# Loops that begin elsewhere, and an output buffer that TensorE transposes one stage later

## The chip, the cores and the metric

The kernel runs on one core of a Trainium2 chip. The metric is the device time of one execution in microseconds (us); smaller is better. Each time is a median over executions, and the profiled execution is one more of them, taken with a trace. The core has five engines with instruction streams of their own, which meet through semaphores: TensorE (PE; its weight loads are PEld), VectorE (DVE), ScalarE (ACT), GpSimd (POOL) and SyncE (SP, which issues the transfers).

## The reference, cut to what matters

```python
# x: (16, 192, 32, 32): 16 images, 192 channels, 32 x 32 = 1024 tokens
x = x + conv_block(group_norm(x))                  # all images, before anything below
t = to_tokens(x)                                   # (16, 1024, 192)
h = layer_norm(t)
q, k, v, g = split(h @ W_qkvg + b_qkvg)
weights = softmax(q @ k.T * scale)
gw = softmax(g @ W_gp); gw = gw @ gw.T
weights = weights * (gw is among the 204 largest of its row)
t = t + (weights / (weights.sum(-1) + 1e-8) @ v) @ W_proj + b_proj
h = layer_norm(t)
m = top 2 of 4 of softmax(h @ gate_w + gate_b), normed to sum 1
t = t + sum over e of m[:, e] * (gelu(h @ w1[e] + b1[e]) @ w2[e] + b2[e])
x = from_tokens(t)                                 # back to channels by tokens
```

Below, the last line but one is "the experts" and the last line "the output": a transposition of the sum, 1024 tokens by 192 channels, to channels by tokens.

## The kernel before

The conv block of all images runs first, to about 305 us of the trace. Then the images go through one at a time. One image's 1024 tokens are 8 tiles of 128. `t2` [128, 8, 192] holds the tokens after attention, and the experts add to it in place (line 1589), so that it ends as the output in tokens-major form.

One **turn** for image i (with f = i-1) has three stages on every engine:

- *the norms* (`tokens_and_gates(i, f)`): TensorE transposes the normed tokens of f into `X2` for the experts, and those of i into `X1` for attention (`second_norm_T` and line 479, one line in the trace). ACT makes the fp16 high parts (line 861), DVE the low parts (line 1289). Then come the router, the query, key and value products and the gates.
- *the experts* of f (`experts`): 8 units of 6 hidden tiles, up products in lines 485 to 489, GELU on ACT (line 944), split into high and low parts by ACT and POOL, down products in lines 627 to 632, and DVE's gated sum of each tile of 128 tokens from PSUM banks 6 and 7 (line 1589). Between these sums DVE searches, for image i, the threshold that keeps 204 weights of each row: it counts four tiles itself in a round (line 1485, the first round is `first_counts`) and ACT counts the other four (line 929). The last step is a branch (`exact_rows`, an `If` on DVE) that is taken for few images.
- *attention* of i (`attention`): exponentials on ACT (line 974), masking on DVE (line 1605), transposes of the weights on TensorE (line 673), high parts on ACT (line 982), low parts on DVE (line 1613), the value products (lines 685 to 687), and the division with the sum into `t2` (line 1625). The first scores are computed during the experts.

**The seam** is where the experts of f end and attention of i begins. Before, it also carries the output of f: TensorE transposes `t2` in four halves into PSUM banks 4 to 7 (`outputs`, line 652), ACT copies the four halves to `o_main` and `rem` (lines 963 and 965), and SP stores them. The transposed weights use the same banks, so TensorE waits for all four copies (`out_copied`) before the first of them.

The order on each engine is written out by hand: an engine runs its instructions as they stand in the program, and a wait at the head of its queue holds all behind it. Nothing is scheduled by a planner. TensorE, DVE, ACT and POOL each run a hardware loop (`Fori(1, LAST)`, images 1 to 14) whose body is one turn; the turn of image 15 stands behind the loop a second time. So a turn is joined to the next by a backward jump, 13 times on each engine. Line 734 is the jump of TensorE, 1663 that of DVE, 1010 that of ACT. All of them stand behind attention, ahead of the norms.

Of the kernel before, what the change touches and what calls it, by code (L numbers as in the profile page):

```python
# [8 lines left out]
ALU = mybir.AluOpType  # L9
# [48 lines left out]
ACT_TILES = TILES // 2  # L58

# [35 lines left out]
def build(nc, x_in, consts, cW1, cb1, cW2, cb2, alpha, beta, Wqkvg, bqkvg, Wproj, bproj, Wgp,  # L95
# [6 lines left out]
    with ctx:  # L102
# [44 lines left out]
        t2 = sb("t2", [128, TILES, CH])  # L147
        xn = sb("xn", [128, TILES, 256])
# [159 lines left out]
        def _(sp):  # L308
# [36 lines left out]
            with sp.Fori(1, images) as i:  # L345
                sp.wait_ge(s.tok_done, 4 * i)
                load_image(i)
                load_conv_result(i)
                store_image(i - 1, i)
# [5 lines left out]
        def _(pe):  # L355
# [183 lines left out]
            def tokens_and_gates(i, f):  # L539

                for m in range(2):
                    pe.wait_ge(s.tok_copied, 4 * i + 2 * m + 2)
                    if f is not None:
                        second_norm_T(f, m)
                    pe.wait_ge(s.xn_ready, 2 * i + m + 1)
                    if f is not None and m == 1:
                        pe.wait_ge(s.t2_ready, TILES * (f + 1))
                    for half in (2 * m, 2 * m + 1):
                        transposed(xn, s.xt_done, 4, half, 0)
# [96 lines left out]
            def outputs(f, halves):  # L646

                for half in halves:
                    c = slice(0, 128) if half % 2 == 0 else slice(REM, CH)
                    pe.wait_ge(s.y_acc, 4 * (UNITS * (f + 1) - 1 + half // 2))  # L650
                    for k in range(4):
                        last = nc.tensor.transpose(PS[:, 4 + half, k * 128:(k + 1) * 128], t2[:, 4 * (half // 2) + k, c], ident)
                    last.then_inc(s.ot_done, 1)
# [10 lines left out]
            def attention(i, f, following):  # L664
# [26 lines left out]
                if f is not None:  # L691
                    outputs(f, range(0, 2))
                scores(i, 2)
                if f is not None:
                    outputs(f, range(2, 4))
                    pe.wait_ge(s.out_copied, 4 * f + 2)
                pe.wait_ge(s.v_lo_done, 4 * (i + 1))
                for n in range(TILES):
                    weights_T(n)
                    if n == 0 and f is not None:  # L700
                        pe.wait_ge(s.out_copied, 4 * (f + 1))
                    if n + 3 < TILES:
# [17 lines left out]
            def turn(i, following):  # L720
# [18 lines left out]
            router(LAST)  # L739
            experts(LAST, 0, None)  # L740
# [4 lines left out]
        def _(act):  # L745
# [122 lines left out]
            def tokens_and_gates(i, f):  # L868
# [82 lines left out]
            def experts(f, early, search_image):  # L951
                for k in range(early, STEPS):
# [4 lines left out]
            def outputs(f):  # L957
                act.wait_ge(s.out_stored, 32 * f + 32)
                for half in range(4):
# [8 lines left out]
            def attention(i, f, following):  # L968
# [18 lines left out]
                if f is not None:  # L987
                    outputs(f)
# [16 lines left out]
            def turn(i, following):  # L1005
                tokens_and_gates(i, i - 1)
                experts(i - 1, EARLY, i)
# [8 lines left out]
            outputs(LAST)  # L1016
# [73 lines left out]
        def _(dve):  # L1090
# [484 lines left out]
            def experts(f, search_image):  # L1575

                slots = search_slots(search_image) if search_image is not None else [([[]] * 4, [])] * UNITS
                if search_image is not None:
                    first_counts()
                for u in range(UNITS):  # L1580
# [4 lines left out]
                    for k in range(4):  # L1585
# [3 lines left out]
                        v.scalar_tensor_tensor(t2[:, n, :], ps[:, 0:CH], mg[:, n, e:e + 1], t2[:, n, :], ALU.mult,  # L1589
# [18 lines left out]
            def attention(i, f, following):  # L1608
# [49 lines left out]
            def turn(i, following):  # L1658
                tokens_and_gates(i, i - 1)
                experts(i - 1, i)  # L1660
                attention(i, i - 1, following)

            with dve.Fori(1, LAST) as i:
                turn(i, True)
            turn(LAST, False)
# [4 lines left out]
            router_weights(LAST)  # L1670
            experts(LAST, None)
# [22 lines left out]
```

## Time and profile before

| what | us |
|---|---|
| median of 3 executions | 3513.54 (3513.13 to 3514.76) |
| the profiled execution | 3508.87 |
| its span (first to last instruction) | 3507.0 |
| TensorE busy | 2944.9 (84%) |
| VectorE busy | 2528.4 (72%) |
| ScalarE busy | 1938.9 (55%) |
| GpSimd busy | 1165.3 (33%) |
| mean granted TensorE clock | 0.932 of full speed |

### The profile page before, as it was taken

The page shows a single profiled execution, that of the slowest core. Times are in us where ns is not written, and L with a number is a line of the kernel's source. Part 1 is how long each engine was busy: PE and PEld are TensorE (multiplying, and loading weights), DVE is VectorE, ACT ScalarE, POOL GpSimd, SP SyncE. Part 2 cuts the span into 40 slices and gives each one's busy share as a digit, 9 for nine tenths or more (in the row PEclk, how much of TensorE's full clock was granted, in tenths as well). Part 3 has the DMA queues.
Part 4 walks back from the last instruction along what each step waited for, and adds up shares of the span by engine and source line. Part 5 has one row for each costly group of instructions (what it writes and reads, how often), then busy time and mean ns, then how long its engine had stood idle before and what let it go on. Part 6 is the DMA issues. An engine that isn't in the chain of part 4 may idle for free.

```text
span 3507.0 us, 66609 instructions
## 1 busy us (share of the span) xinstructions
PE 2944.9 (84%) x23376; PEld 2083.2 (59%) x23376; DVE 2528.4 (72%) x5877; ACT 1938.9 (55%) x3323; POOL 1165.3 (33%) x986
## 2 busy tenths in 40 slices
PE   1544898969989898989789898898989899898989
PEld 1423565746656566666556666565756666565667
DVE  5558687776868777686777768686777768677761
ACT  5142755628365563837456383745647384655644
POOL 0010433505243251524325152433515242342514
PEclk9667999989999999999999899999999999999999
DMA  8100000000000000000000000000000000000000
GB/s 211 32 19 1 1 20 2 1 20 1 20 2 20 2 1 20 1 21 1 20 2 1 20 1 20 1 20 2 1 21 1 21 1 20 2 19 2 1 10 10
DMA packets 26231, 52.40 MB, mean 15 GB/s; under 512 B 11506, under 2 KB 15250, under 8 KB 25811
## 3 DMA queue, kind: packets, MB, share of 16 engines
q1 hardware_dynamic: 15056, 40.16, 4.2%
q10 hardware_dynamic: 10754, 7.00, 0.9%
q8 instruction: 219, 3.59, 0.4%
q14 instruction: 202, 1.65, 0.1%
HBM read 33.78 MB, written 13.37 MB: 13 GB/s over the span
## 4 chain that ended last, share of the span: by engine, by line
issue 45%; PE 24%; DVE 12%; POOL 10%; DVEq 6%; ACT 2%; ACTq 1%; DMA 1%; POOLq 0%; SPq 0%
DVEq L1095 5%; POOL h_lo L1045 5%; DVE scr L1485 5%; PE PS L632 3%; PE PS L631 3%; PE PS L630 3%; PE PS L485 2%; PE PS L487 2%; PE PS L486 2%; PE PS L488 2%; PE PS L489 2%; DVE t L1589 2%; POOL rstd L1040 2%; POOL t L1053 1%; POOL V L1057 1%
## 5 line engine op out<-in xcount | busy, mean ns | idle before, releaser
L1045 POOL TENSOR_TENSOR h_lo<-h,h_hi 128x512 f16<-128x512 f32 x768 | 940.8, 1258 | 794.9 <-ACT h_hi L937 794.9
L630 PE MATMUL PS<-W2hl,h_hi 128*128 128x192 f16 x3072 | 755.7, 246 | 0.0
L631 PE MATMUL PS<-W2hl,h_hi 128*128 128x192 f16 x3072 | 755.7, 246 | 0.0
L632 PE MATMUL PS<-W2hl,h_lo 128*128 128x192 f16 x3072 | 755.7, 246 | 0.0
L944 ACT ACTIVATE h<-PS,b_col 128x512 f32<-128x512 f32 x768 | 532.7, 696 | 346.5 <-PE PS L489 344.0
L1485 DVE TENSOR_SCALAR_CACHE_REDUCE scr<-gw,PS 128x1024 f16<-128x1024 f32 x384 | 490.4, 1277 | 16.7 <-ACT gw L913 6.3
L1589 DVE SCALAR_TENSOR_TENSOR t<-PS,mg,t 128x192 f32<-128x192 f32 x512 | 208.4, 414 | 386.3 <-PE PS L632 333.9
L937 ACT CAST h_hi<-h 128x512 f16<-128x512 f32 x768 | 463.4, 623 | 0.0
L1040 POOL TENSOR_TENSOR rstd<-rstd,half_exp 128x4 f32<-128x4 f32 x64 | 66.4, 1038 | 929.5 <-DVE rstd L1299 929.5
L485 PE MATMUL PS<-X,W1hi 128*128 128x512 f16 x768 | 292.0, 380 | 50.4 <-ACT h L944 28.0
L982 ACT CAST WT<-PS 128x512 f16<-128x512 f32 x256 | 137.7, 589 | 343.4 <-PE PS L673 343.0
L630 PEld LDWEIGHTS PS<-W2hl,h_hi 128*128 128x128 f16 x3072 | 300.7, 98 | 15.0
L929 ACT ACTIVATE scr<-gw,nthr 128x1024 f16<-128x1024 f32 x256 | 295.3, 1154 | 14.5 <-DVE nthr L1494 8.3
L631 PEld LDWEIGHTS PS<-W2hl,h_hi 128*128 128x128 f16 x3072 | 300.6, 98 | 0.0
L632 PEld LDWEIGHTS PS<-W2hl,h_lo 128*128 128x128 f16 x3072 | 300.6, 98 | 0.0
L486 PE MATMUL PS<-X,W1lo 128*128 128x512 f16 x768 | 291.6, 380 | 0.0
L487 PE MATMUL PS<-X,W1hi 128*128 128x512 f16 x768 | 291.6, 380 | 0.0
L488 PE MATMUL PS<-X,W1st 128*128 128x512 f16 x768 | 291.5, 380 | 0.0
L489 PE MATMUL PS<-X,W1st 128*128 128x512 f16 x768 | 291.3, 379 | 0.0
L685 PE MATMUL PS<-V,WT 128*128 128x192 f16 x1024 | 252.1, 246 | 32.1 <-issue 28.8
L687 PE MATMUL PS<-V,WT 128*128 128x192 f16 x1024 | 251.9, 246 | 0.0
L686 PE MATMUL PS<-V,WT 128*128 128x192 f16 x1024 | 251.8, 246 | 0.0
(360 smaller groups left out, 6085.4 us busy)
## 6 DMA issues: line engine op xcount, KB each, us to landing
x_main<-x SPq DMA_DIRECT2D x16, 512.0 KB, 5.0
out<-o_main SPq DMA_DIRECT2D x16, 512.0 KB, 2.9
gw<-x SPq DMA_DIRECT2D x8, 768.0 KB, 7.3
rem<-x SPq DMA_DIRECT2D x16, 256.0 KB, 4.8
out<-rem SPq DMA_DIRECT2D x16, 256.0 KB, 3.5
E<-x SPq DMA_DIRECT2D x4, 768.0 KB, 8.3
X<-x SPq DMA_DIRECT2D x4, 768.0 KB, 8.8
h_lo<-L_ffn_w ACTq DMA_DIRECT2D x2, 576.0 KB, 7.1
```

What stands on the lines that cost most here:

```text
L485: mm(o, lh, rh, start=True, stop=False)
L486: mm(o, ll, rh, start=False, stop=False)
L487: mm(o, lh, rl, start=False, stop=False)
L488: mm(o, lr, rr, start=False, stop=False)
L489: return mm(o, both_rests, rr2, start=False, stop=True)
L630: mm(o, h_hi[:, u % 2, j, tok], W2hl[:, e * HT + j, 0:CH], start=False, stop=False)
L631: mm(o, h_hi[:, u % 2, j, tok], W2hl[:, e * HT + j, CH:2 * CH], start=False, stop=False)
L632: last = mm(o, h_lo[:, u % 2, j, tok], W2hl[:, e * HT + j, 0:CH], start=False, stop=j == HT - 1)
L937: nc.scalar.copy(h_hi[:, u % 2, j, :], h32[:, k % 4, :]).then_inc(s.h_hi_done, 1)
L944: a(h32[:, k % 4, :], bank(up_bank(k)), ACT.Gelu, bias=b1_col[:, e * HT + j:e * HT + j + 1], scale=1.0 / (S_X * S_W)).then_inc(s.h_act, 1)
L1045: g.tensor_tensor(h_lo[:, u % 2, j, :], h32[:, k % 4, :], h_hi[:, u % 2, j, :], ALU.subtract).then_inc(s.h_lo_done, 1)
L1485: settled(v.tensor_scalar(junk[0], gw[:, n, :], thr[:, n:n + 1], None, ALU.is_ge, ALU.add, accum_out=cnt[:, n:n + 1]))
```

## The change

It has two parts.

**A buffer of its own for the experts' sum.** `y`, as large as `t2`, takes the sum: the first expert reads `t2` and writes `y`, the others add to `y`. TensorE transposes `y` and no longer `t2`. Attention of i may then write `t2` while the output of f is still in `y`, and the output moves: its first two halves are transposed behind attention of i, the other two within the norms of image i+1 (`tokens_and_gates(i + 1, i, i - 1)`), behind the first transposes of `X2`. ACT copies two halves ahead of the `X2` high parts of each pair. At the seam TensorE now waits only until the experts' last sum is done. SP's stores lag two images behind, and it loads two images ahead of its loop.

**Loops that begin elsewhere.** A loop's body still is one turn, but begins at another point of it: TensorE's behind the norms and gates, at the experts; DVE's behind `first_counts`, just ahead of the first sum of the experts, with a wait there until `y` has been transposed; ACT's within the experts, behind hidden step 18 of 48 (`TURN`). POOL's loop stays.

```diff
@@ PE
-            def tokens_and_gates(i, f):
+            def tokens_and_gates(i, f, older=None):
                 for m in range(2):
                     pe.wait_ge(s.tok_copied, 4 * i + 2 * m + 2)
                     if f is not None:
                         second_norm_T(f, m)
+                    if older is not None and m == 0:
+                        pe.wait_ge(s.t2_ready, TILES * (f + 1))
+                        outputs(older, range(2, 4))
                     pe.wait_ge(s.xn_ready, 2 * i + m + 1)
+                    if older is not None:
+                        pe.wait_ge(s.out_copied, 4 * older + 2 * m + 2)
...
-                        last = nc.tensor.transpose(PS[:, 4 + half, k * 128:(k + 1) * 128], t2[:, 4 * (half // 2) + k, c], ident)
+                        last = nc.tensor.transpose(PS[:, 4 + half, k * 128:(k + 1) * 128], y[:, 4 * (half // 2) + k, c], ident)
...
                 pe.wait_ge(s.bad_ready, i + 1)
-                if f is not None:
-                    outputs(f, range(0, 2))
                 scores(i, 2)
-                if f is not None:
-                    outputs(f, range(2, 4))
-                    pe.wait_ge(s.out_copied, 4 * f + 2)
                 pe.wait_ge(s.v_lo_done, 4 * (i + 1))
                 for n in range(TILES):
                     weights_T(n)
                     if n == 0 and f is not None:
-                        pe.wait_ge(s.out_copied, 4 * (f + 1))
+                        pe.wait_ge(s.y_acc, 4 * UNITS * (f + 1))
...
-                tokens_and_gates(i, i - 1)
                 experts(i - 1, EARLY, gates_done, first_scores)
-                attention(i, i - 1, following)
-
+            tokens_and_gates(1, 0)
             with pe.Fori(1, LAST) as i:
-                turn(i, True)
-            turn(LAST, False)
+                experts_and_scores(i)
+                attention(i, i - 1, True)
+                outputs(i - 1, range(0, 2))
+                tokens_and_gates(i + 1, i, i - 1)
+            experts_and_scores(LAST)
+            attention(LAST, LAST - 1, False)
+            outputs(LAST - 1, range(0, 2))
+            pe.wait_ge(s.t2_ready, TILES * (LAST + 1))
+            outputs(LAST - 1, range(2, 4))
...
@@ ACT
                 for halves in (range(0, 2), range(2, 4)):
+                    if older is not None:
+                        outputs(older, halves)
                     if f is not None:
                         high_parts(X2, s.x2t_done, s.x2t_hi, f, 0, halves)
...
                 exps(0)
                 exps(1)
-                if f is not None:
-                    outputs(f)
                 for n in range(TILES):
                     high_weights(n)
...
+            tokens_and_gates(1, 0)
+            experts(0, EARLY, 1, TURN)
             with act.Fori(1, LAST) as i:
-                turn(i, True)
-            turn(LAST, False)
+                experts(i - 1, TURN, i)
+                attention(i, i - 1, True)
+                tokens_and_gates(i + 1, i, i - 1)
+                experts(i, EARLY, i + 1, TURN)
...
@@ DVE
-                if search_image is not None:
-                    first_counts()
                 for u in range(UNITS):
...
-                        v.scalar_tensor_tensor(t2[:, n, :], ps[:, 0:CH], mg[:, n, e:e + 1], t2[:, n, :], ALU.mult,
+                        v.scalar_tensor_tensor(y[:, n, :], ps[:, 0:CH], mg[:, n, e:e + 1], (t2 if e == 0 else y)[:, n, :], ALU.mult,
...
-                        if n == 1 and f is not None:
-                            dve.wait_ge(s.ot_done, 4 * i)
                         attended(n - 1)
...
+            tokens_and_gates(1, 0)
+            first_counts()
+            with dve.Fori(1, LAST) as i:
                 experts(i - 1, i)
-                attention(i, i - 1, following)
-
-            with dve.Fori(1, LAST) as i:
-                turn(i, True)
-            turn(LAST, False)
+                attention(i, i - 1, True)
+                tokens_and_gates(i + 1, i)
+                first_counts()
+                dve.wait_ge(s.ot_done, 4 * i)
+            experts(LAST - 1, LAST)
...
```

In the listings below a row is an instruction: line, operation, output<-inputs and shape. Lines of the changed kernel are higher by some 10 to 20 (652 became 668, 673 became 689, 485 to 489 became 496 to 500, 479 became 490, 1589 became 1607).

TensorE at the seam, before, from the last down product of the experts to the first scores behind the first transposed weights:

```order
L632 MATMUL PS<-W2hl,h_lo 128x192
L650 ISA
L652 MATMUL PS<-cst,t2 128x128 x8
L485 MATMUL PS<-X1,Q 128x512
...
L489 MATMUL PS<-X1,Q 128x512
L650 REGISTER_ALU
L652 MATMUL PS<-cst,t2 128x128 x8
L696 ISA
L673 MATMUL PS<-cst,E 128x128 x8
L485 MATMUL PS<-X1,Q 128x512
```

The same stretch now:

```order
L648 MATMUL PS<-W2hl,h_lo 128x192
L673 ISA
L496 MATMUL PS<-X1,Q 128x512
...
L500 MATMUL PS<-X1,Q 128x512
L708 REGISTER_ALU
L689 MATMUL PS<-cst,E 128x128 x8
L712 REGISTER_ALU
L673 REGISTER_ALU
L496 MATMUL PS<-X1,Q 128x512
```

The sixteen transposes of the output are gone from the seam. On TensorE they stand now between attention's last value product and the norms, and the loop's jump, which was here, is gone:

```order
L703 MATMUL PS<-V,WT 128x192
L666 ISA
L668 MATMUL PS<-cst,y 128x128 x8
L553 REGISTER_ALU
L518 ISA
L490 MATMUL PS<-cst,xn 128x128 x8
L666 REGISTER_ALU
L668 MATMUL PS<-cst,y 128x128 x8
L559 ISA
L561 ISA
L490 MATMUL PS<-cst,xn 128x128 x8
```

Two batches of eight transposes lie around the first eight of the norms. On ACT the seam was this before (a wait is named in brackets):

```order
L974 ACT_TABLE_LOAD [waits negm_ready]
L974 ACTIVATE E,esum<-PS,negm 128x1024 [waits v_lo_done]
L974 ACTIVATE E,esum<-PS,negm 128x1024 [waits negm_ready]
L958 ISA
L963 COPY o_main<-PS 128x512 [waits ot_done,out_stored]
L965 COPY rem<-PS 64x512 [waits ot_done]
L963 COPY o_main<-PS 128x512 [waits ot_done]
L965 COPY rem<-PS 64x512 [waits ot_done]
L981 ISA
L982 CAST WT<-PS 128x512 [waits wt_done]
```

and is now:

```order
L990 ISA [waits v_lo_done]
L994 ACT_TABLE_LOAD
L994 ACTIVATE E,esum<-PS,negm 128x1024 [waits negm_ready]
L990 REGISTER_ALU
L994 ACTIVATE E,esum<-PS,negm 128x1024 [waits negm_ready]
L1001 ISA
L1002 CAST WT<-PS 128x512 [waits wt_done]
```

The four copies between the second exponential and the first high part are gone. On DVE the jump stood between the statistics of the last attended tile and the norms:

```order
L1625 SCALAR_TENSOR_TENSOR t<-PS,rden,t 128x192 [waits av_done]
L1628 BN_STATS st<-t 128x6 [waits t2_ready]
L1663 REGISTER_ALU
L1663 COMPARE_AND_BRANCH
L1296 BN_AGGR mv<-st 128x2 x4
L1299 TENSOR_SCALAR rstd<-mv 128x4
```

and stands now between the four counts of `first_counts` and the first four sums of the experts:

```order
L1505 TENSOR_SCALAR scr,PS<-gw,PS 128x1024 [waits gw_ready]
L1505 TENSOR_SCALAR scr,PS<-gw,PS 128x1024 x3
L1676 REGISTER_ALU [waits ot_done]
L1676 COMPARE_AND_BRANCH
L1607 SCALAR_TENSOR_TENSOR y<-PS,mg,t 128x192 [waits f2_done] x4
```

What has moved is the jump alone: counts and sums keep their order.

## Rows read from the trace of the kernel before

**Rows 1.** List of waits: engine, line, releaser: us in total, times, longest.

```profile
PE PS L479 <- DVE xn L1308: 142.6, 49, 6.5
...
DVE mv L1296 <- issue: 45.0, 15, 3.6
...
PE PS L673 <- ACT rem L965: 40.7, 15, 2.9
```

**Rows 2.** Timeline of a seam, ACT: start, us, engine, line, operation, [idle before <-releaser].

```profile
1527.70 1.11 ACT L974 ACTIVATE E<-PS,negm 128x1024 f32<-128x1024 f32 x1 [5.67 <-DVE negm L1601]
...
1528.80 0.58 ACT L963 COPY o_main<-PS 128x512 f32<-128x512 f32 x1
...
1531.23 1.07 ACT L982 CAST WT<-PS 128x512 f16<-128x512 f32 x2
```

**Rows 3.** The same seam on DVE.

```profile
1524.35 0.74 DVE L1589 SCALAR_TENSOR_TENSOR t<-PS,mg,t 128x192 f32<-128x192 f32 x2 [3.82 <-issue]
1525.01 1.28 DVE L1605 SCALAR_TENSOR_TENSOR E<-gw,kth,E 128x1024 f32<-128x1024 f32 x1
...
1529.09 0.15 DVE L1601 TENSOR_SCALAR negm<-mx 128x1 f32<-128x1 f32 x1
1531.84 1.29 DVE L1613 TENSOR_TENSOR WT<-PS,WT 128x512 f16<-128x512 f32 x2 [2.60 <-ACT WT L982]
```

**Rows 4.** The same seam on TensorE.

```profile
1526.15 1.04 PE L652 MATMUL PS<-cst,t 128*128 128x128 f32 x8
1530.04 1.09 PE L673 MATMUL PS<-cst,E 128*128 128x128 f32 x8 [2.85 <-ACT rem L965]
```

**Rows 5.** Timeline of the norms behind a jump (image 7), all engines.

```profile
1572.46 0.36 DVE L1628 BATCH_NORM_STATS2 st<-t 128x6 f32<-128x192 f32 x1
...
1575.73 1.07 ACT L861 CAST X<-PS 128x512 f16<-128x512 f32 x2 [2.71 <-issue]
1576.08 0.38 DVE L1296 BATCH_NORM_AGGREGATE mv<-st 128x2 f32<-128x6 f32 x4 [3.26 <-issue]
...
1579.71 3.68 PE L479 MATMUL PS<-cst,xn 128*128 128x128 f32 x16 [6.31 <-DVE xn L1308]
...
1587.55 0.61 PE L485 MATMUL PS<-X,Ahi 128*128 128x512 f16 x1
```

**Rows 6.** The norms of image 15, which stand behind the loop: no jump taken.

```profile
3191.01 0.36 DVE L1628 BATCH_NORM_STATS2 st<-t 128x6 f32<-128x192 f32 x1
...
3191.61 0.38 DVE L1296 BATCH_NORM_AGGREGATE mv<-st 128x2 f32<-128x6 f32 x4 [0.24 <-issue]
...
3202.89 0.61 PE L485 MATMUL PS<-X,Ahi 128*128 128x512 f16 x1
```

**Rows 7.** First sums of the experts on DVE, and TensorE's third tile of down products.

```profile
1428.45 0.74 DVE L1589 SCALAR_TENSOR_TENSOR t<-PS,mg,t 128x192 f32<-128x192 f32 x2 [0.17 <-issue]
...
1428.92 0.26 PE L627 MATMUL PS<-cst 128*128 128x192 f16 x1 [0.43 <-DVE t L1589]
```

**Rows 8.** The stretches that hold the other new jumps: TensorE, then ACT.

```profile
1420.87 0.39 PE L485 MATMUL PS<-X,W1hi 128*128 128x512 f16 x1 [1.49 <-ACT gw L913]
...
1446.09 0.69 ACT L944 ACTIVATE h<-PS,b_col 128x512 f32<-128x512 f32 x1 [0.61 <-PE PS L489]
```

**Rows 9.** Windows behind two seams, and of rows 7 and 8: window, length, TensorE busy, granted clock, DMA share, GB/s.

```profile
1128.10:1134.10 6.00, 5.88 (x30) 0.72 0.61 181
...
1530.00:1536.00 6.00, 5.84 (x48) 1.00 0.63 184
...
1418.10:1434.00 15.90, 13.98 (x111) 1.00 0.00 2
```

**Rows 10.** Chain that ended last: start, us, what; attention of two images, then a sum.

```profile
1117.38 50.60 issue
...
1318.64 48.87 issue
...
1428.45 0.43 DVE t L1589
```

More of the change, by code:

```diff
@@ L58 @@
 ACT_TILES = TILES // 2
+TURN = 3 * HT
 C_ID, C_UP, C_GRP, C_HM, C_P4, C_LT, C_UT, C_IOTA = 0, 128, 640, 736, 740, 744, 760, 776
@@ L147, in build @@
         t2 = sb("t2", [128, TILES, CH])
+        y = sb("y", [128, TILES, CH])
         xn = sb("xn", [128, TILES, 256])
@@ L344, in _, with load_next @@
             sp.dma_start(b2_two[1:2, :], b2_low).then_inc(s.b2_moved, 16)
-            with sp.Fori(1, images) as i:
+            def load_next(i):
                 sp.wait_ge(s.tok_done, 4 * i)
@@ L348, in _ @@
                 load_conv_result(i)
-                store_image(i - 1, i)
+            load_next(1)
+            load_next(2)
+            with sp.Fori(3, images) as i:
+                store_image(i - 3, i - 2)
+                load_next(i)
+            store_image(LAST - 2, LAST - 1)
+            store_image(LAST - 1, LAST)
             store_image(LAST, images)
@@ L718, in _, with experts_and_scores @@
             attention(0, None, True)
-            def turn(i, following):
+            def experts_and_scores(i):
                 def gates_done():
@@ L739, in _ @@
             router(LAST)
+            pe.wait_ge(s.out_copied, 4 * LAST)
             experts(LAST, 0, None)
@@ L866, in tokens, with tokens_and_gates @@
                     nc.scalar.copy(t[:, 2 * g:2 * g + 2, :].rearrange("p k c -> p (k c)"), bank(g, 2 * CH)).then_inc(s.tok_copied, 1)
-            def tokens_and_gates(i, f):
+            def tokens_and_gates(i, f, older=None):
                 for halves in (range(0, 2), range(2, 4)):
+                    if older is not None:
+                        outputs(older, halves)
                     if f is not None:
@@ L949, in expert_step, with experts @@
                     high_hidden(f, k)
-            def experts(f, early, search_image):
-                for k in range(early, STEPS):
+            def experts(f, early, search_image, to=STEPS):
+                for k in range(early, to):
                     expert_step(f, k)
@@ L955, in experts, with outputs @@
                         count_round(search_image, k // HT - 1)
-            def outputs(f):
+            def outputs(f, halves):
                 act.wait_ge(s.out_stored, 32 * f + 32)
-                for half in range(4):
+                for half in halves:
                     act.wait_ge(s.ot_done, 4 * f + half + 1)
@@ L1003, in _ @@
             attention(0, None, True)
-            def turn(i, following):
-                tokens_and_gates(i, i - 1)
-                experts(i - 1, EARLY, i)
-                attention(i, i - 1, following)
+            tokens_and_gates(1, 0)
+            experts(0, EARLY, 1, TURN)
             with act.Fori(1, LAST) as i:
-                turn(i, True)
-            turn(LAST, False)
+                experts(i - 1, TURN, i)
+                attention(i, i - 1, True)
+                tokens_and_gates(i + 1, i, i - 1)
+                experts(i, EARLY, i + 1, TURN)
+            experts(LAST - 1, TURN, LAST)
+            attention(LAST, LAST - 1, False)
+            outputs(LAST - 1, range(4))
             high_parts(X2, s.x2t_done, s.x2t_hi, LAST, 0)
@@ L1015, in _ @@
             experts(LAST, 0, None)
-            outputs(LAST)
+            outputs(LAST, range(4))
         @block.gpsimd
@@ L1656, in _ @@
             attention(0, None, True)
-            def turn(i, following):
-                tokens_and_gates(i, i - 1)
+            tokens_and_gates(1, 0)
+            first_counts()
+            with dve.Fori(1, LAST) as i:
                 experts(i - 1, i)
-                attention(i, i - 1, following)
-            with dve.Fori(1, LAST) as i:
-                turn(i, True)
-            turn(LAST, False)
+                attention(i, i - 1, True)
[3 more added lines that the diff above has]
+            experts(LAST - 1, LAST)
+            attention(LAST, LAST - 1, False)
             second_variance(1)
@@ L1670, in _ @@
             router_weights(LAST)
+            dve.wait_ge(s.ot_done, 4 * LAST)
             experts(LAST, None)
```

## The prediction

> **What bounds the kernel now.** I read the list of waits first, for what is late once in every turn, and then three stretches of one turn in the timeline: the seam, the norms, and the first down products. TensorE is the engine that is nearly always busy, and within the experts it has no idle time to give. So a turn gets shorter only where TensorE waits. The list shows two such places: 142.6 us before the transposes of the norms (line 479), which wait for DVE, and 40.7 us before the first transposed weights (line 673), 15 times, which wait for ACT's copies of the output [rows 1]. A third entry explains part of the first: DVE itself stands for 45.0 us before line 1296, 15 times, with nothing to wait for [rows 1]. That is the place behind its loop jump.
>
> At the seam the reader is to see who is late last. DVE leaves its branch at 1524.35 and masks tile 0 by 1526.29 [rows 3]. TensorE could transpose the first weights then, but does so at 1530.04, behind 2.85 us of idle time [rows 4], as ACT has the four output copies between its second exponential, which ends at 1528.81, and its first high part at 1531.23 [rows 2]. DVE's low parts wait for that high part for another 2.60 us [rows 3].
>
> In the norms the reader is to compare two images. Behind a jump, DVE stands for 3.26 us between lines 1628 and 1296, and ACT for 2.71 us [rows 5]. For image 15, whose norms follow the loop without a jump, DVE stands for 0.24 us [rows 6].
>
> **The change part by part.** Durations are those of the profiled execution, 3508.87 us, which lies 4.67 us under the median of the runs shown. I apply the differences to the median.
>
> *The seam.* Sixteen transposes (two batches of eight, 1.04 us each [rows 4]) and four copies (some 0.58 us each [rows 2]) leave it. With no output in the banks, the first weights can be transposed at about 1526.35 and are done by 1527.45, before the second exponential ends. The high part then starts at 1528.81 in place of 1531.23: 2.42 us. What is late next is that exponential, which waits for DVE's maximum (5.67 us of idle time before it [rows 2]), and DVE, whose next maximum is ready at 1529.24 [rows 3], just ahead of the low parts, which could begin at about 1529.4. So the whole 2.42 us goes through, with nothing further behind it. Images 1 to 15 have such a seam: 15 x 2.42 = **-36.3 us**. Below, the bound is 2.2 us if DVE is a little late: -33.
>
> *DVE's jump out of the norms.* The two images are a measurement of it. From the end of line 1628 to the first query product it takes 1587.55 - 1572.82 = 14.73 us with a jump [rows 5] and 3202.89 - 3191.37 = 11.52 us without [rows 6]; the difference is 3.21 us. There all other engines jump or don't as DVE does, so it prices all their jumps together. 13 jumps: 13 x 3.21 = **-41.7 us**.
>
> *DVE's jump at its new place.* It now stands behind the four first counts and ahead of the first sum. In the trace this sum follows the counts with 0.17 us of a gap, and TensorE's third tile of down products starts only when it is done, 0.43 us late [rows 7]; the two banks that hold the results are both full until then. The chain that ended last goes through this very sum [rows 10]. So DVE is the late one here, and each us that it loses is lost to TensorE, which has no idle time behind this place. The price of a jump on DVE: (45.0 - 2 x 0.24) / 13 = 3.42 us [rows 1, 6], less the gap of 0.17 us: 3.25 us. Each count ends with a drain, so the jump can't start under it. 13 x 3.25 = **+42.3 us**. The bounds are 0 (the jump is fetched ahead, as the 0.24 us of the fall-through would have it) and 3.82 us, the longest row of a branch on DVE [rows 3], x 13 = 50. I take the value of the jump itself. DVE's jump is thus moved from one exposed place to another, and the two cancel.
>
> That row bears on a rule. DVE stands for 3.26 us behind the taken jump and 0.24 us where it falls through [rows 5, 6]. The Trainium skill, "Runtime: NRT & Kernel Launch", section "Instruction fetch mechanics", says that a taken branch whose target lies outside the two pages held must fetch the target by DMA before going on; by it a jump costs the same wherever it stands, which speaks against the gain that moving it might bring, and the trace agrees.
>
> *The jumps of TensorE and ACT.* TensorE's now stands before the first up products of the loop, where it waits 1.49 us for ACT anyway [rows 8]. Its price is unknown as no row shows it alone; bounds are 0 and DVE's 3.42 us. I take 0: TensorE would resume at most some 2 us late, and the third tile is late by DVE's 3.25 us in any case, which covers it. ACT's now stands behind a count, ahead of a GELU that waits 0.61 us for TensorE [rows 8]. At 2.71 us [rows 5] it makes that GELU some 2 us late; TensorE fills four banks with up products before it needs that GELU's bank back, and that covers it. Without that cover it would be 2.1 x 13 = 27 us. I take 0.
>
> *The output in the norms.* TensorE's 2 x 1.04 us lie in its idle 6.31 us [rows 5]: cost 0. ACT's four copies, 2.35 us, come ahead of the high parts of `X2`. Before, ACT stood for 2.71 us behind its jump [rows 5]; that time is now free for two of them, and the other two come while DVE still norms the next tiles. By my count of the new order the last high parts come at most 0.4 us late. 14 x 0.2 = **+2.8 us**, with bounds 0 and 14 x 2.35 = 33.
>
> *The rest.* `y` has the shape of `t2`, so the sums cost the same. DVE's wait for the output's transposes in attention goes, the one at its new loop end is long met. SP's stores and loads lie beside the experts, which don't wait for them. The outputs of image 14 behind the loop wait for nothing that is late. 0 each.
>
> *The granted clock.* Behind some seams TensorE's clock is granted in full, behind others not: 1.00 in 5 of 15 windows, as at 1530.00, 0.72 to 0.73 in 8, as at 1128.10 [rows 9], less in 2. A drop costs 50.60 - 48.87 = 1.73 us [rows 10]. The seam's idle time shrinks, so half of the ten drops may go: -8.7 us. But 3.25 us of new idle time come into the first down products; half of 13 drops: +11.2 us. Net **+2.5 us**; the bounds are -17 and +22.
>
> Sum: -36.3 - 41.7 + 42.3 + 2.8 + 2.5 = -30.4 us, so 3513.54 - 30.4 = **3483 us**. Its own range is 3460 (the clock's better bound, no cost in the norms) to 3500 (a jump of 3.82 us, 2.2 us at the seam, 0.4 us in the norms, some clock).
>
> **The rivals.**
>
> *DVE's jump costs nothing at its new place* (the target is held already, or the code comes in while a count runs). For it: the sums of the first unit and the code behind the jump are the same instructions as before. Against it: each count is drained, and every taken jump of the trace shows its full price. Then 3483 - 42.3 = **3441 us**. Chance 0.10. The Trainium skill, "Advanced Engine Details and Errata", section "Control Flow Timing", gives about 108 ns for compare-and-branch; by that page alone the new place would cost 13 x 0.108 = 1.4 us (an estimate), and the time would be near 3442. The row of 3.26 us [rows 5] differs from it, and decides.
>
> *The idle time of the new place drops the clock in every turn, and the seams keep their drops.* For it: 2.85 us of idle time at the seam [rows 4] come ahead of a drop ten times in fifteen. Against it: 1.49 us in the same stretch as the new place [rows 8] leave the clock at 1.00 there [rows 9]. The clock term is then 13 x 1.73 = 22.5 in place of 2.5: **3503 us**. Chance 0.13; a third of it lies within 0.2% of before, as with a price of 2.2 us per drop it is 3509.
>
> *Slower: the output lands on the path of the norms.* Copies and transposes come in ahead of work that DVE and TensorE wait for: if the second two copies wait for TensorE's second batch, and that batch for the attended tokens, all of it delays the last high parts, and the queries with them. Price: 4 x 0.58 + 2 x 1.04 = 4.4 us in place of 0.2, x 14 = 59: **3542 us**. It ends above before from (3513.5 - 3483) / 14 = 2.2 us of delay per turn. For it: ACT's slack in the norms is thin by my count. Against it: TensorE is idle there for 6.31 us, and ACT waits for it. Chance 0.12.
>
> **How the numbers follow.** The forecast has 0.65, the rivals 0.10, 0.13 and 0.12. About 0.2%, 7 us, is what a measurement of this kernel can tell from no change, so faster begins below 3506.5. Faster: 0.65 + 0.10 + 0.09 - 0.02 for the forecast's upper tail = 0.82. Within: 0.04 + 0.02 = 0.06. Slower: 0.12. The range leaves out the slower rival and a little more: 3440 to 3509.
>
> **What would show it.** At the seam, line 1002's first cast right behind the second exponential, and the first transposed weights right behind the masking of tile 0. In the norms, DVE's row behind line 1628's counterpart with some 0.2 us of idle time, and 11.5 us from there to the first query product. At the experts, DVE's first sum with some 3.4 us of "issue" before it, and TensorE's third tile with some 3.5 us. A turn is then some 2 us shorter. The prediction is wrong if that first sum shows no gap, if the norms take over 12.5 us, or if the seam's gain turns up as new idle time before the first value products.

## The result, and the profile after

The changed kernel takes **3468.23 us** (median of 4 executions, 3467.28 to 3468.72) beside 3513.34 us of the kernel before: ratio 0.9876, 95% interval 0.9864 to 0.9889, faster by 1.2%, 45 us. The forecast was 3483 us, 30 us less, with a range of 3440 to 3509. The profiled executions differ by 41.3 us in their spans (3507.0 and 3465.7); most of the rest is that the profiled execution of before lay 4.5 us under its median.

Each turn, cut at five points of the trace, shows where the time went. The table gives means in us over eleven of the images 2 to 14; images 2 and 7 take the branch `exact_rows` at the seam, "the exact path", and are left out. *Norms*: last value product of attention to first query product. *Gates*: from there to the first tile of down products. *Two tiles*: to the third tile. *Experts*: to the start of the last tile. *Seam*: to the first value product. *Values*: to the last.

| kernel | norms | gates | two tiles | experts | seam | values | turn |
|---|---|---|---|---|---|---|---|
| before | 17.50 | 37.37 | 3.74 | 92.64 | 12.61 | 36.75 | 200.59 |
| changed | 14.08 | 39.78 | 4.08 | 92.64 | 10.27 | 36.91 | 197.76 |
| difference | -3.42 | +2.41 | +0.34 | 0.00 | -2.34 | +0.16 | -2.83 |

At the seam of image 6, the one of [rows 2 to 4], the timeline of the changed kernel has on TensorE, ACT and DVE (start, us, engine, line, operation, idle before it and its releaser):

```profile
1510.73 1.06 PE L689 MATMUL PS<-cst,E 128*128 128x128 f32 x8 [0.88 <-DVE E L1623]
1513.25 0.39 PE L496 MATMUL PS<-X,Q 128*128 128x512 f16 x1 [1.46 <-ACT E L994]
...
1511.99 1.11 ACT L994 ACTIVATE E<-PS,negm 128x1024 f32<-128x1024 f32 x1 [6.89 <-DVE negm L1619]
...
1513.09 1.06 ACT L1002 CAST WT<-PS 128x512 f16<-128x512 f32 x2
...
1513.70 1.29 DVE L1631 TENSOR_TENSOR WT<-PS,WT 128x512 f16<-128x512 f32 x2 [0.17 <-ACT WT L1002]
```

The first weights are transposed right behind the masking, ACT's high part follows its second exponential at once, and DVE waits 0.17 us for it in place of 2.60 [rows 3]. DVE's second maximum ended 0.17 us before that, so it is nearly late next, as forecast.

In the norms of image 7 (compare [rows 5]), on DVE, TensorE and ACT:

```profile
1554.61 0.36 DVE L1646 BATCH_NORM_STATS2 st<-t 128x6 f32<-128x192 f32 x1
1555.05 0.38 DVE L1316 BATCH_NORM_AGGREGATE mv<-st 128x2 f32<-128x6 f32 x4
...
1555.24 1.04 PE L668 MATMUL PS<-cst,y 128*128 128x128 f32 x8
1558.64 1.09 PE L490 MATMUL PS<-cst,xn 128*128 128x128 f32 x8 [2.37 <-DVE xn L1328]
...
1566.40 0.61 PE L496 MATMUL PS<-X,Ahi 128*128 128x512 f16 x1
...
1555.07 0.59 ACT L983 COPY o_main<-PS 128x512 f32<-128x512 f32 x1
...
1559.33 1.07 ACT L879 CAST X<-PS 128x512 f16<-128x512 f32 x2 [1.97 <-PE PS L490]
```

DVE runs from one statistic into the next. From the end of line 1646 to the first query product it takes 11.43 us, where image 15 of before took 11.52 [rows 6]. ACT still stands for 1.97 us waiting for TensorE after two copies, and TensorE for 2.37 us after the second batch of transposes: the output costs the norms nothing.

At the first down products of image 6 (compare [rows 7]; the last row is TensorE's first up product behind its jump, [rows 8] in before):

```profile
1412.85 0.74 DVE L1607 SCALAR_TENSOR_TENSOR y<-PS,mg,t 128x192 f32<-128x192 f32 x2 [3.31 <-PE PS L648]
...
1413.33 0.26 PE L643 MATMUL PS<-cst 128*128 128x192 f16 x1 [1.12 <-DVE y L1607]
...
1402.91 0.38 PE L496 MATMUL PS<-X,W1hi 128*128 128x512 f16 x1 [2.26 <-ACT gw L933]
```

and TensorE's six us behind that jump (window, length, busy time, granted clock, DMA share, GB/s):

```profile
1402.90:1408.90 6.00, 5.99 (x20) 0.72 0.02 5
```

DVE stands for 3.31 us; the releaser named had long been done, the chain below has the true one. TensorE's jump costs 2.26 - 1.49 = 0.77 us more idle time than [rows 8]. Then its up products run at a granted clock of 0.72, where it was 1.00 in [rows 9]: part of the window at the lower level, 1.2 GHz. In all 13 turns with a taken jump there that is so, in none of before. Yet the third tile still waits for DVE, 1.12 us here and 0.78 in the mean of the eleven images. The chain that ended last, in the same place, goes through DVE's jump (start, us, what):

```profile
1409.70 0.07 DVEq L1676
1409.77 2.95 issue
...
1412.85 0.43 DVE y L1607
...
1413.33 0.26 PE PS L643
```

### The profile page after: what moved, and what is told of

Its sections match the earlier page's. It is cut to its first block, busy times and chain, and to the rows that moved or that the text cites. A ratio compares the mean times of both kernels' runs of the same rounds, so it can differ in the third digit from the quotient of the medians.

```text
span 3465.7 us, 66695 instructions
## 1 busy us (share of the span) xinstructions
PE 2954.4 (85%) x23376; PEld 2074.8 (60%) x23376; DVE 2524.8 (73%) x5877; ACT 1934.9 (56%) x3323; POOL 1168.4 (34%) x986
## 3 DMA queue, kind: packets, MB, share of 16 engines
q14 instruction: 201, 1.65, 0.2%
## 4 chain that ended last, share of the span: by engine, by line
issue 42%; PE 26%; DVE 13%; POOL 10%; DVEq 6%; ACT 2%; ACTq 1%; DMA 1%; POOLq 0%; SPq 0%
DVEq L1115 5%; DVE scr L1505 4%; POOL h_lo L1065 4%; PE PS L648 3%; PE PS L647 3%; PE PS L646 3%; PE PS L496 2%; PE PS L497 2%; PE PS L498 2%; PE PS L500 2%; PE PS L499 2%; DVE y L1607 2%; POOL rstd L1060 2%; POOL t L1073 1%; POOL V L1077 1%
## 5 line engine op out<-in xcount | busy, mean ns | idle before, releaser
L496 PE MATMUL PS<-X,W1hi 128*128 128x512 f16 x768 | 296.5, 386 | 63.0 <-ACT h L964 28.0
L994 ACT ACTIVATE E<-PS,negm 128x1024 f32<-128x1024 f32 x128 | 144.3, 1127 | 347.2 <-DVE negm L1619 347.1
L1607 DVE SCALAR_TENSOR_TENSOR y<-PS,mg,y 128x192 f32<-128x192 f32 x384 | 156.5, 414 | 223.7 <-PE PS L648 179.6
L499 PE MATMUL PS<-X,W1st 128*128 128x512 f16 x768 | 297.7, 388 | 0.0
L498 PE MATMUL PS<-X,W1hi 128*128 128x512 f16 x768 | 297.6, 388 | 0.0
L500 PE MATMUL PS<-X,W1st 128*128 128x512 f16 x768 | 296.6, 386 | 0.0
L701 PE MATMUL PS<-V,WT 128*128 128x192 f16 x1024 | 252.2, 246 | 35.1 <-issue 31.7
L703 PE MATMUL PS<-V,WT 128*128 128x192 f16 x1024 | 251.9, 246 | 0.0
```

Of the source, the lines that this page charges most:

```text
L496: mm(o, lh, rh, start=True, stop=False)
L498: mm(o, lh, rl, start=False, stop=False)
L499: mm(o, lr, rr, start=False, stop=False)
L500: return mm(o, both_rests, rr2, start=False, stop=True)
```

## The experiments

All are versions of the changed kernel or of the one before; `...` marks lines left out of an edit. Times are medians; "before" is measured beside each on the same chip (3511.97 to 3513.95 us). The first four ask whether DVE's jump sets the third tile's time alone, and whether each part of the change brings what its term says.

**DVE's jump moved on by one unit.**

```diff
...
+            experts(0, 1, range(0, 1))
             with dve.Fori(1, LAST) as i:
-                experts(i - 1, i)
+                experts(i - 1, i, range(1, UNITS))
                 attention(i, i - 1, True)
                 tokens_and_gates(i + 1, i)
                 first_counts()
                 dve.wait_ge(s.ot_done, 4 * i)
+                experts(i, i + 1, range(0, 1))
...
```

> The changed kernel with DVE's jump moved on by one unit: from ahead of the experts' first sum to behind the search step of unit 0, where DVE stands for 5.87 us before the first sum of unit 1 in the changed kernel's trace. TensorE's jump stays. Theory A (the two jumps lie side by side: TensorE reaches the third tile of down products late by its own jump, 0.77 us, and by up products at a lower clock behind it, 1.84 us, so that taking DVE's 3.1 us away uncovers them): only TensorE's idle time ahead of the third tile goes, some 0.9 us a turn, 13 x 0.9 = 12: about 3456 us. Theory B (DVE's jump alone sets the end there, as the prediction's sum has it): 13 x 3.1 = 40 us less, about 3428 us.

Measured: 3469.93 us, ratio 0.9879 (0.9862 to 0.9895), no gain over 3468. Theory B falls: 40 us are not there. Theory A's 12 us do come at the third tile, and are lost again. "Two tiles" falls from 4.08 to 3.14 us, 13 x 0.94 = 12. But the experts take 92.99 in place of 92.64 us, as DVE now stands for some 0.47 us in unit 4 in each turn (the first row is of the list of waits, as in [rows 1]), and the granted clock falls behind 14 of 15 seams, where the changed kernel has 9 (the second row is the six us behind the seam of image 6, which ran at 1.00 in the changed kernel):

```profile
DVE scr L1505 <- issue: 6.6, 14, 0.5
```

```profile
1511.80:1517.80 6.00, 4.50 (x17) 0.72 0.00 0
```

**TensorE's jump moved to the end of attention.**

```diff
+            experts_and_scores(1)
+            attention(1, 0, True)
-            with pe.Fori(1, LAST) as i:
+            with pe.Fori(2, LAST) as i:
+                outputs(i - 2, range(0, 2))
+                tokens_and_gates(i, i - 1, i - 2)
                 experts_and_scores(i)
                 attention(i, i - 1, True)
-                outputs(i - 1, range(0, 2))
-                tokens_and_gates(i + 1, i, i - 1)
...
```

> The changed kernel with TensorE's jump moved from the experts' first up products to the end of attention, ahead of the output's first transposes, where TensorE waits for DVE. The turn of image 1 stands ahead of the loop, so TensorE jumps 12 times in place of 13. DVE's jump stays before the first sum. Theory A (only the later of the two counts, and that is DVE's): the first down products come 2.5 us earlier, the third tile does not: 3468 us, within 4. Theory B of the other kind (TensorE's lateness is the price, DVE's is hidden): 13 x 2.5 = 33 us less, about 3436 us.

Measured: 3489.3 us (0.9936, 0.9919 to 0.9952): 21 us *slower* than the changed kernel, which neither theory had. The first down products do come 2.2 us earlier (gates 37.55), and the third tile does not (two tiles 6.72): DVE's jump is what it waits for. The 21 us lie behind it: experts 93.54, values 37.67. In all 13 turns with DVE's jump TensorE now stands for 3.35 to 3.63 us ahead of the third tile, and in 8 of them the clock falls behind it; in the other five it doesn't. The first row is the timeline of image 6, one of the five, and the second the window behind that tile for image 7, one of the eight:

```profile
1423.31 0.26 PE L643 MATMUL PS<-cst 128*128 128x192 f16 x1 [3.52 <-DVE y L1611]
```

```profile
1622.40:1628.40 6.00, 6.00 (x44) 0.72 0.02 4
```

Over all turns the experts take 13 us more. Another 12 are late in the values, where the clock falls in 7 turns and in none of the changed kernel's; what sets it off there no run shows. The seams, with fewer drops, give 8 back. In the changed kernel the clock falls earlier, in up products that are not on the path, and is back at the third tile.

**Both moves together**: the two diffs above in one kernel.

> Both moves together: DVE's jump behind the search step of unit 0, TensorE's at the end of attention. Theory A (each covers the other): the third tile of down products comes 3.0 us earlier in 13 turns, from 43.8 us behind the first query product to 40.8: 39 us less, about 3429 us; the two single moves together would have given 12. Theory C (the norms then pay for TensorE's jump, as the output's transposes come late behind it and ACT's copies with them): up to 13 x 1 us of this back, 3442 us.

Measured: **3429.72 us** (0.9764, 0.9748 to 0.9780), 38.5 us less than the changed kernel, where the two moves alone cost 2 and 21. Gates and two tiles fall to 37.26 + 3.74 us, as in before; the norms rise by 0.3 us only. On DVE, the first sum now follows the counts at once, and the sum behind the jump waits for TensorE anyway:

```profile
1400.36 0.74 DVE L1611 SCALAR_TENSOR_TENSOR y<-PS,mg,t 128x192 f32<-128x192 f32 x2 [0.18 <-issue]
...
1412.22 0.42 DVE L1611 SCALAR_TENSOR_TENSOR y<-PS,mg,t 128x192 f32<-128x192 f32 x1 [6.12 <-PE PS L648]
```

So each jump covers the other: two late engines meet at the third tile, and taking one away shows the other.

**The output alone, loops as before.** `y` and the output in the norms as changed; the three loops begin at the norms, behind a written-out turn of image 1. TensorE as in the run before last, ACT and DVE likewise:

```diff
+            experts(0, 1)
+            attention(1, 0, True)
-            with dve.Fori(1, LAST) as i:
-                experts(i - 1, i)
-                attention(i, i - 1, True)
-                tokens_and_gates(i + 1, i)
+            with dve.Fori(2, LAST) as i:
+                tokens_and_gates(i, i - 1)
                 first_counts()
-                dve.wait_ge(s.ot_done, 4 * i)
+                dve.wait_ge(s.ot_done, 4 * i - 4)
+                experts(i - 1, i)
+                attention(i, i - 1, True)
...
```

> One part of the change alone: the buffer y and the output in the norms as changed, but the loops of TensorE, DVE and ACT begin where they did before, at the norms (the turn of image 1 stands ahead of the loop, so 12 jumps each). The prediction's sum: the seam gives 15 x 2.3 = 34, the norms keep their jump: 3513 - 34 = 3479 us. If ACT's jump and the four copies behind it land on the path of the norms, up to 2.4 us a turn come back: 3479 + 13 x 2.4 = 3510 us. A jump in three engines fewer would show as 3 us less.

Measured: 3501.34 us (0.9960, 0.9945 to 0.9975). The seam gave its part (10.01 in place of 12.61 us), but the norms take 19.45 us. Not by ACT: on DVE a second gap stands behind the jump's, in all 12 turns that have the jump (timeline, then its row in the list of waits):

```profile
1572.34 0.38 DVE L1321 BATCH_NORM_AGGREGATE mv<-st 128x2 f32<-128x6 f32 x4 [3.11 <-issue]
...
1574.74 0.62 DVE L1395 BATCH_NORM_STATS2 st<-t 128x6 f32<-128x192 f32 x2 [1.77 <-issue]
```

```profile
DVE st L1395 <- issue: 22.9, 13, 2.2
```

**The loops alone, output at the seam.** From the kernel before, with the three loops as changed; on TensorE:

```diff
-                tokens_and_gates(i, i - 1)
                 experts(i - 1, EARLY, gates_done, first_scores)
                 attention(i, i - 1, following)
...
+            tokens_and_gates(1, 0)
             with pe.Fori(1, LAST) as i:
                 turn(i, True)
+                tokens_and_gates(i + 1, i)
```

> The other part of the change alone: the loops of TensorE, DVE and ACT begin where the change has them, the output stays at the seam, from t2, as before. By the prediction's sum, with the stages as the changed kernel's trace has them: the norms give 13 x 3.4 = 44 and the experts' begin takes 13 x 2.9 = 37, so about 7 us less than before: 3506 us. The two parts are not additive by the run with the output alone (12 us less) and the whole (45 us less): if the surplus of 33 us lies in the norms, where ACT's jump and the four copies meet, this run gives about 3506; if it lies in the moved loops themselves, about 3480.

Measured: 3515.53 us (1.0002, 0.9992 to 1.0012): no difference. Norms 14.08 us (-3.42), gates 39.68 (+2.31), two tiles 4.90 (+1.16): what the norms give, the experts' begin takes. Not all of this is the jump. The first sum starts 8.87 us behind the first count in place of 5.85, which is 3.02; the other 0.46 is a first count that comes later. It is late in turns 5 to 12, in which the six us behind the first query product run at a granted clock of 0.51 to 0.55, where the others have over 0.7. Without it, 13 x 0.46 = 6 us, the run would lie near the 3506 expected.

**ACT's jump moved back too**, on top of both moves.

```diff
-            experts(0, EARLY, 1, TURN)
-            with act.Fori(1, LAST) as i:
-                experts(i - 1, TURN, i)
-                attention(i, i - 1, True)
-                tokens_and_gates(i + 1, i, i - 1)
-                experts(i, EARLY, i + 1, TURN)
+            experts(0, EARLY, 1)
+            attention(1, 0, True)
+            with act.Fori(2, LAST) as i:
+                tokens_and_gates(i, i - 1, i - 2)
+                experts(i - 1, EARLY, i)
+                attention(i, i - 1, True)
...
```

> Both jumps moved as in the run at 3430 us, and ACT's jump moved back to the end of attention, ahead of its output copies in the norms (12 jumps). Theory: in the run with the output alone the norms took 19.45 us in place of 17.5 because ACT does the copies behind its own jump of some 2.7 us; with DVE on time this costs more, not less: 2 to 3.4 us a turn, 12 x 2 to 12 x 3.4 = 24 to 41 us more: 3454 to 3471 us. Rival: the 19.45 us came from DVE and TensorE jumping there; then ACT's jump is covered and this gives 3430 us.

Measured: 3428.28 us (0.9761, 0.9744 to 0.9777), as without it. The theory falls, the rival holds: ACT's copies behind its jump cost nothing. At the first of them it waits for TensorE's transposes in any case:

```profile
1543.23 0.58 ACT L987 COPY o_main<-PS 128x512 f32<-128x512 f32 x1 [2.29 <-PE PS L668]
```

That left the second gap on DVE as the cause of the 19.45 us, and the next run tests it.

**The output alone, its DVE code shifted.** The run with the output alone, with this ahead of DVE's loop:

```diff
+            for _ in range(12):
+                settled(v.memset(filler[:, :], 0.0))
             with dve.Fori(2, LAST) as i:
```

> The run with the output alone, once more, with 24 more instructions on DVE (small writes to a scratch tile and their drains) ahead of its loop, so that the loop's code lies elsewhere in memory. In the earlier run DVE stood a second time in the norms, 1.77 us ahead of the second statistics (22.9 us over 13 images), waiting for nothing the profile shows, ten instructions behind its jump. Theory (it waits for code, as the loop's beginning lies across a boundary, and the four copies cost nothing): that row goes, 3501 - 23 = 3478 us. Rival (the copies and transposes in the norms cause it): 3501 us as before.

Measured: 3467.01 us (0.9874, 0.9856 to 0.9891). The gap at line 1395 is gone (image 7; 3.27 us are the jump's own):

```profile
1557.76 0.38 DVE L1321 BATCH_NORM_AGGREGATE mv<-st 128x2 f32<-128x6 f32 x4 [3.27 <-issue]
1558.22 0.17 DVE L1324 TENSOR_SCALAR rstd<-mv 128x4 f32<-128x4 f32 x1
1558.34 0.62 DVE L1395 BATCH_NORM_STATS2 st<-t 128x6 f32<-128x192 f32 x2
```

The norms take 17.43 us, as in before, and the run is 34 us faster than the same instructions 24 places earlier, 11 more than expected. Summed over all turns, the norms give 22 us of this, the gates 6, the experts and the seams 4 each, and the values take 2 back. The trace of the earlier run also speaks for a wait for code: in each of the 12 turns two packets of instructions, 8 KB each, start between 0.9 us ahead of the second gap and 0.2 us into it, as two do behind the jump itself; which engine they are for, it doesn't tell. In this placement, and with 12 jumps in place of 13, the output's move alone is worth as much as the whole change; nearly all of it lies at the seam, where the clock falls behind 5 seams in place of 10 in before.

**No jumps**: the loops of TensorE, DVE and ACT written out, from the changed kernel and from the one before.

```diff
-            with dve.Fori(1, LAST) as i:
+            for i in range(1, LAST):
...
```

> The changed kernel with the image loops of TensorE, DVE and ACT written out, turn after turn, so that none of them jumps there. It bounds what their jumps cost in any place. If the two moved jumps are hidden as the run at 3430 us suggests, this saves at most TensorE's 12 x 0.3 us in the norms and a gap of 0.37 us in unit 4: 3420 to 3428 us. If the hidden jumps still cost something that the stages don't show, it is below 3415 us. If code that is streamed once costs more than code of a loop, it is above 3435 us.

> The changed kernel with its loops written out, once more, as the measure on the same chip for the run beside it: 3422 us, within 3.

> The kernel before with the image loops of TensorE, DVE and ACT written out, so that none of them jumps at the norms; the output stays at the seam. The norms take 14.1 us in place of 17.5 in 13 turns, as for image 15: 44 us less; the experts 0.46 us less in each, 6 us: about 3463 us. Together with the changed kernel written out (3422 us) it prices the output's move by itself: some 40 us if all is additive; the prediction had 36 less 3. If the jumps' time comes back elsewhere, as in the run with the loops moved alone, it stays above 3490.

Measured: from the changed kernel 3421.77 us, again 3423.44 (0.9740, 0.9726 to 0.9753); from before 3458.11 us (0.9846, 0.9829 to 0.9864). Without jumps the loops' place has no meaning, and the output's move is worth 3458 - 3422 = 36 us. The norms take 13.97 us with the output in them and 14.01 without, so it costs nothing there. The jumps of before are worth 3512 - 3458 = 54 us, those of the changed kernel 3468 - 3422 = 46, and with two of them hidden 3430 - 3422 = 8. Some 6 us of 54 and 46 are not jumps: the experts are 0.46 us shorter per turn, of which more below.

**Idle products at the seam**, on the version without jumps.

```diff
...
+                if f is not None:
+                    for _ in range(3):
+                        mm(PS[:, 4, :], Q[:, 2, 0:128], X1[:, 0, 0:512], start=True, stop=True)
                 for n in range(TILES):
                     weights_T(n)
                     if n == 0 and f is not None:
                         pe.wait_ge(s.y_acc, 4 * UNITS * (f + 1))
+                        for _ in range(6):
+                            mm(PS[:, 6, :], Q[:, 2, 0:128], X1[:, 0, 0:512], start=True, stop=True)
...
```

> The changed kernel with its loops written out (3422 us), and at each seam nine products whose result nobody reads on TensorE, in two gaps of its idle time: three of 0.22 us ahead of the first transposed weights (0.9 us idle there), six behind them (1.46 us idle), into banks that are free. Theory (the granted clock falls behind most seams, some 1.7 us lost in 12 of 15, because TensorE is idle there): the first six us of attention run at the full clock in most turns, 12 to 20 us less, 3402 to 3410 us. Rival (the clock falls for what happens earlier or later): the same 3422 us, or some us more, as the products delay the weights.

> As the run with nine idle products at the seam (3415 us), but only the six behind the first transposed weights, none ahead of them. Theory (TensorE's idle time at the seam as a whole lowers the clock there): the three ahead are needed too, and this lies between, near 3419 us, with a lower clock behind some seams. Rival (the gap of 1.46 us behind the weights is what counts): 3415 us, with the full clock behind all seams; and if the fill had no effect, both runs give 3422.

Measured: 3415.45 us with nine (0.9728, 0.9712 to 0.9744), **3414.04 us** (0.9714, 0.9701 to 0.9727) with the six behind alone. The latter ran on the same chip as the 3423.44 for none. The clock falls behind 12 of 15 seams without them, behind 2 with them, the two images on the exact path. The six us behind the seam of image 6, without them and with the six (window, busy, granted clock):

```profile
1495.40:1501.40 6.00, 4.43 (x17) 0.72 0.00 0
```

```profile
1493.70:1499.70 6.00, 5.84 (x40) 1.00 0.00 0
```

The seam shrinks from 10.75 to 9.36 us, and 0.3 us come back in the gates and 0.15 in the values. The number of such seams also moves without a fill, from 4 to 14 in the runs above; what speaks for the fill is that both runs with it have the same two. The three products ahead of the weights are not needed: the rival holds. This is the fastest version, 2.9% under before.

## Why the prediction was right or wrong

**The seam** (-36.3, bound -33). Measured 15 x 2.34 = 35 us with what the clock did there. Right in its path and near in size, and the exponential and the next maximum are late next, as it said.

**The norms** (-41.7, and +2.8 for the copies). 13 x 3.42 = 44.5 us less: the jump's place there was worth 0.2 us more than the two images showed, and the copies cost nothing. The rival that the output lands on the path falls; with ACT's jump put back it still doesn't lie there.

**DVE's jump at its new place** (+42.3). It goes through, one for one: the third tile starts 0.47 us behind the first sum in before and in the changed kernel, and the chain shows it. The term was too large: gates and two tiles rise by 2.41 + 0.34 = 2.75 us, x 13 = 36. The step that failed is taking the whole 3.42 us less a gap of 0.17: in the trace, the first sum starts 8.82 us behind the first count in place of 5.85, 2.97 us more, and the first count 0.2 us sooner behind the first query product. "The two cancel" is borne out by the loops moved alone (1.0002), 3.42 against 3.02 us per turn, with the lower clock there making up the rest. The rival that the jump is free there falls with it.

**TensorE's and ACT's jumps** (0 each). For the sum that held, and for the reason given: TensorE's lateness is covered by DVE's. That "no row shows it alone" is not so: TensorE's branch rows at line 734 of before have a median of 3.48 us. What the text did not have is that TensorE's clock falls behind its jump, in all 13 turns (in 8 of 13 with the loops moved alone), and in no turn of a run that has no jump there. So TensorE is 2.4 us late at the first tile, and at the third it would be 1.9 us late by itself (gates and two tiles of the first experiment, 43.01, against 41.11 in before). That is near the "some 2 us" of the text, but by luck: only 0.77 us of it is idle time from the jump, and the rest the clock. DVE's 2.75 us left 0.85 us of cover. DVE's jump was not the only thing to hide; the prediction's picture, in which the third tile waits for DVE alone, would have made the first experiment 40 us faster, and it was no faster.

**The clock** (+2.5). Wrong in its parts. "Half of the ten drops may go" at the seam: one went, 9 are left. "Half of 13 drops" behind new idle time in the down products: there are none there; they lie in the up products, where they cost nothing. The rival that the clock falls in every turn had its premise met and its price wrong, as the drop came under DVE's cover. In the open, with TensorE's jump moved, drops behind the third tile did cost: 13 us for 8 of them.

The norms with the copies (-6) and DVE's jump (-6) make up the 11 us by which the spans differ from the forecast (41 against 30); both terms erred on one side.

The written-out turns are 0.46 us shorter in the experts (92.18 against 92.64). The traces show where: at four tiles of units 4 to 7, at which DVE is late. In a loop DVE works out the count that a wait is to reach with register instructions (lines 1600 and 1605) just ahead of the sum. In unit 4 of image 6 two sums stand behind 0.25 and 0.16 us of "issue" in the changed kernel and 0.15 and 0.09 written out. No run tests this by itself.

What stays open is why some seams lower the clock and others don't where nothing is added.

## What to carry to other kernels

A loop's jump took some 3 us here on each engine: 3.42 on DVE, 2.71 on ACT, 3.48 on TensorE. Moving it paid where the engine waits longer than that in any case and no other engine is late at the same point. Look where the neighbours' jumps land: two late engines that meet at one point hide each other, and here only moving both showed a gain. Test parts of a change with the code at more than one address: 24 instructions that do no work of the kernel made 34 us here. Where TensorE stands idle ahead of dense work, look at the granted clock behind it, and weigh a few products that nobody reads.

## What was not expected of the hardware

- DVE stood a second time, 1.77 us, some ten instructions behind a taken jump, in one placement of the loop and not in another shifted by 24 instructions. The Trainium skill, "Runtime: NRT & Kernel Launch", section "Instruction fetch mechanics", says that prefetch is purely sequential, and that a taken branch whose target lies outside the two pages held waits until the target's page is fetched. The 3.11 us behind this jump agree with that. These two runs and the instruction packets at the second gap fit a wait for the page behind the target as well.
- Idle time of TensorE can be paid for twice, once as it stands and once by a lower clock behind it. 3.35 to 3.63 us ahead of a tile came before a granted clock of some 0.72 over the next six us in 8 of 13 turns, and such a drop took 1.65 us; in the other five turns the clock stayed up. Six products in a gap of 1.46 us kept it at 1.00 behind 13 of 15 seams, where it was so behind 3 without them.
